# Cross-attention by autocorrelation, then attention and experts: low halves of Q and K and the division's products on GpSimd, other small work in other units of the loop

## What was changed

Six things move. The low halves of Q and K of batch i+2 are made by GpSimd, behind the masks of units 4 and 6. The two products of the softmax's division are made by GpSimd, behind the mask of unit 5. The seven steps of the choice of an expert, spread over units 1 to 4 of VectorE, stand all in unit 1. The two reciprocals, one each in units 3 and 4 ahead of the row maximum, stand in unit 4 ahead of and behind it. On GpSimd the token scales go from unit 1 to unit 3, and the residual half of the rows to be sorted goes from unit 3 to unit 1. The rotation gets one wait, since the low half now reads `qk` on another engine.

```diff
         def rows_due(i, u, par):
-            if u == 3 and has(i) and has(i - 2):
+            if u == 1 and has(i) and has(i - 2):
                 yield i - 2, par
...
+        def low_half(eng, b, n, high, done):
+            wait(eng, stack_in[b % 2], 256 * (b // 2))
+            eng.wait_ge(high, b + 1)
+            eng.tensor_tensor(parts[:, b % 2, n, 1, :], qk[:], parts[:, b % 2, n, 0, :], ALU.subtract).then_inc(done, 1)
+
+        def normalize(eng, b, c):
+            eng.wait_ge(parts_in, 8 * b + 8)
+            eng.wait_ge(rec_ok, 2 * b + c + 1)
+            wait(eng, fin_pe, b)
+            of = slice(P * c, P * c + P)
+            eng.tensor_tensor(attnT[:, of], numer[:, of], denom[:, of], ALU.mult).then_inc(attn_ok, 1)
...
         # GpSimd, unit u of step i
                     if has(i):
                         mask(pool, UNITS * i + u, u)
-                    if u == (1 if has(i) else 0) and has(i + 3):
+                    if u == (3 if has(i) else 0) and has(i + 3):
                         token_scales(pool, i + 3)
                     if u == 2 and has(i) and has(i + 2):
                         latent_scales(pool, i + 2)
+                    if u == 4 and has(i) and has(i + 2):
+                        low_half(pool, i + 2, 0, q_hi, q_ok)
+                    if u == 6 and has(i) and has(i + 2):
+                        low_half(pool, i + 2, 1, k_hi, k_ok)
+                    if u == 5 and has(i - 1) and has(i):
+                        for c in range(2):
+                            normalize(pool, i - 1, c)
...
         # VectorE, rotate
             dve.wait_ge(tmp, b + 1)
+            if b > 1:
+                dve.wait_ge(*((k_ok, b) if filled is q_pe else (q_ok, b + 1)))
             dve.tensor_tensor(qk[:], rope[:, 0:T], rope[:, T:2 * T], ALU.add).then_inc(total, 1)
...
         # VectorE, unit u of step i
-                    if u == 4 and has(i) and has(i + 2):
-                        low_half(dve, i + 2, 0, q_hi, q_ok)
-                    if u == 6 and has(i) and has(i + 2):
-                        low_half(dve, i + 2, 1, k_hi, k_ok)
...
+                    if u == 1 and has(i) and has(i - 2):
+                        for step in range(CHOICES):
+                            choose(dve, i - 2, step)
                     if has(i - 1) and has(i) and 1 <= u <= 4:
-                        if has(i - 2):
-                            choose(dve, i - 2, 2 * u - 2)
-                        if u >= 3:
-                            sums_inverse(dve, i - 1, u - 3)
-                        if has(i - 2) and 2 * u - 1 < CHOICES:
-                            choose(dve, i - 2, 2 * u - 1)
-                    if u == 5 and has(i - 1) and has(i):
-                        for c in range(2):
-                            normalize(dve, i - 1, c)
+                        if u == 4:
+                            sums_inverse(dve, i - 1, 0)
                     if u == 6 and has(i - 1) and has(i):
                         second_residual(dve, i - 1)
                     if u >= 2 and has(i + 1):
                         row_max(dve, i + 1, 1 - par, u - 2)
+                    if u == 4 and has(i - 1) and has(i):
+                        sums_inverse(dve, i - 1, 1)
```

More of the change, by code:

```diff
@@ L1182, in sums_inverse @@
             dve.reciprocal(denom[:, P * c:P * c + P], denom[:, P * c:P * c + P]).then_inc(rec_ok, 1)
[L1184 to L1190, removed]
         def last_normalized(dve, n):
```

## What the kernel has to compute

```python
# x: (8, 256, 128); xn = rmsnorm(layernorm(x), norm1_w)
q = (xn @ Wq.T).reshape(b, t, 16, 8).transpose(0, 2, 1, 3)
latent = layernorm(xn @ Wdkv.T, ln_g, ln_b)                 # 64 wide
k = (latent @ Wuk.T).reshape(b, t, 16, 8).transpose(0, 2, 1, 3)
v = (latent @ Wuv.T).reshape(b, t, 16, 8).transpose(0, 2, 1, 3)
q, k = apply_rope(q), apply_rope(k)
scores = where(causal, einsum('bhqd,bhkd->bhqk', q, k) / sqrt(8), -inf)
attn = softmax(scores, axis=-1)
y = einsum('bhqk,bhkd->bhqd', attn, v).transpose(0, 2, 1, 3).reshape(b, t, 128) @ Wo.T
x2 = layernorm(x) + y
...
top = argmax(rmsnorm(x2, norm2_w) @ gate_w.T + gate_b)      # one of 4 experts, each 128 -> 512 -> 128
```

## Baseline

| | |
|---|---|
| median of 3 runs | 319.61 us (315.74 to 319.81) |
| profiled execution, time and span | 318.44 us, 316.4 us |
| PE busy | 256.6 us, 81% |
| DVE busy | 185.9 us, 59% |
| ACT busy | 148.0 us, 47% |
| POOL busy | 161.1 us, 51% |
| granted TensorE clock, mean | 0.884 |
| granted clock in 40 slices of 7.9 us | 9999985785569999999955799999999776999998 |

### Its profile

How to read it: one execution, slowest core, us unless ns; L and a number is a source line. 1 busy time by engine, 2 the same in 40 slices (tenths; PEclk the granted TensorE clock), 3 DMA queues, 4 the chain that set the end, 5 groups by cost and what they waited for, 6 DMA issues and landing times. The chain is left out here.

```text
span 316.4 us, 6251 instructions
## 1 busy us (share of the span) xinstructions
PE 256.6 (81%) x1914; PEld 148.5 (47%) x1914; DVE 185.9 (59%) x523; ACT 148.0 (47%) x352; POOL 161.1 (51%) x341
## 2 busy tenths in 40 slices
PE   2839867769799988978799989888897657899892
PEld 2414346522444544544344444544444323698792
DVE  2754905539357496686664397495773644475461
ACT  1021112321635858948714766956759620344330
POOL 8369604220523624836713843836557652176574
PEclk9999985785569999999955799999999776999998
DMA  7920040021001101012011001102000061423220
GB/s 254 386 91 1 0 113 8 12 65 40 19 0 35 36 14 43 16 33 68 3 33 37 34 10 42 54 25 58 20 4 34 20 249 36 115 88 87 86 65 20
DMA packets 19169, 18.60 MB, mean 59 GB/s; under 512 B 2737, under 2 KB 16561, under 8 KB 19009
## 3 DMA queue, kind: packets, MB, share of 16 engines
q1 hardware_dynamic: 15744, 10.22, 11.5%
q10 hardware_dynamic: 2016, 4.83, 4.2%
q0 software_dynamic: 1376, 3.16, 2.9%
HBM read 8.77 MB, written 5.34 MB: 45 GB/s over the span
## 5 line engine op out<-in xcount | busy, mean ns | idle before, releaser
L652 POOL TENSOR_SCALAR_AFFINE_SELECT arena<-arena 128x256 f32<-128x256 f32 x128 | 50.4, 420 | 79.2 <-ACT arena L526 79.1
L1210 DVE TENSOR_REDUCE mx<-PS 128x4 f32<-128x1024 f32 (+1 forms) x48 | 58.3, 1215 | 35.3 <-PE PS L835 34.8
L526 ACT ACTIVATE arena<-PS 128x768 f32<-128x768 f32 x64 | 51.5, 808 | 34.7 <-PE PS L800 34.0
L814 PE MATMUL PS<-arena,vst 128*64 128x256 f32 (+1 forms) x512 | 60.9, 364 | 4.7 <-POOL arena L652 4.7
L814 PEld LDWEIGHTS PS<-arena,vst 128*64 128x64 f32 x512 | 33.3, 146 | 29.7 <-issue 12.1
L1109 PE MATMUL PS<-second,vst 128*128 x152 | 31.7, 297 | 0.0
L832 PE MATMUL PS<-ks,qs 32*128 32x256 f16 (+1 forms) x256 | 21.0, 267 | 10.9 <-DVE mx L1210 7.9
L770 POOL DMA_INDIRECT out<-vst,where x19 | 18.8, 991 | 14.8 <-DVE vst L1480 10.0
L835 PE MATMUL PS<-causal,identb 128*128 128x256 bf16 (+1 forms) x96 | 25.2, 349 | 0.0
L800 PE MATMUL PS<-qs,ks 33*128 33x256 f16 (+1 forms) x256 | 23.2, 262 | 1.8 <-DMA qs<-mneg 1.0
L941 PE MATMUL PS<-fx,w 128*128 128x512 f32 x40 | 23.2, 736 | 0.0
(11 more groups left out here) (199 smaller groups left out, 479.9 us busy)
## 6 DMA issues: line engine op xcount, KB each, us to landing
vst<-sorted_rows SPq DMA_DIRECT2D x19, 128.5 KB, 2.0
qs<-parts SPq DMA_DIRECT2D x64, 32.0 KB
ks<-parts SPq DMA_DIRECT2D x60, 32.0 KB
sorted_rows<-blank SPq DMA_DIRECT2D x4, 385.5 KB, 4.5
w<-pack ACTq DMA_DIRECT2D x1, 1040.5 KB, 9.7
X<-x SPq DMA_DIRECT2D x4, 256.0 KB, 8.5
second<-pack ACTq DMA_DIRECT2D x4, 256.0 KB, 10.6
w<-pack ACTq DMA_DIRECT2D x1, 674.0 KB, 7.4
```

Source lines behind the costliest of these rows:

```text
L526: act.activation(probs[:, u % RING, :].rearrange("p (j c) -> p j c", j=2), EX[u % 2], ACT.Exp, scale=SCALE).then_inc(exp_ok, 1)
L652: pool.affine_select(out=blocks, in_=blocks, compare_op=ALU.is_ge, fill=0.0, base=0, pattern=[[0, 2], [1, P]], channel_multiplier=-1).then ...
L814: ins = pe.matmul(weighted(b)[SIDE * j:SIDE * j + SIDE, u // 4, at:T], vst[:, par, key, h, :], probs[:, u % RING, (T + P) * j + first:(T + ...
L1210: dve.tensor_reduce(mx[:, par, of_tile, 2 * slot:2 * slot + 2 * heads].rearrange("p (m j) -> p m j", j=2), max_banks(b, v).rearrange("p j ...
```

## Expected

In the batch loop TensorE, in order and almost always busy, was taken to be stretched by waits for VectorE. Sum: 319.6 - 6 (maximum) + 2 (late K) - 2 (clock) = 313.6 us, with 307 to 320 holding it 8 times in 10.

## Measured

The edit saved 1.5% of the run time.

| | before | after |
|---|---|---|
| median, 20 runs each | 318.39 us | 315.61 us |
| lowest to highest | 314.43 to 328.45 us | 310.62 to 330.37 us |
| ratio, 95% interval | | 0.9845 (0.9805 to 0.9886) |
| profiled execution, time and span | 318.44 us, 316.4 us | 317.5 us, 315.8 us |
| mean granted clock in it | 0.884 | 0.882 |

The ratio leaves disturbed executions out, so it lies under the quotient of the two medians (0.991). The changed kernel is faster by 1.6%, and its executions spread more than those of before: mean granted clock and time go together, from 310.62 us at 0.917 to 330.37 us at 0.833.

What follows compares the result with a forecast made beforehand.

Steps and rivals of the forecast that it cites:

- The wait ahead of the row maximum: Units 3 and 4: taking the 0.94 us reciprocal and choice steps from ahead of the maximum gains about 1 us a batch, 6 us.
- The cost of a later low half: Q's low half comes some 0.8 us later, behind unit 4's mask, delaying the stacking queue; 2 us taken back for late K.
- GpSimd's prices: About 1.1 us for each 256-wide low half and for the two products on GpSimd, 3.3 us a batch.
- The way to the other side: Later low halves delay stacked Q and K by over 2 us in six batches, TensorE's clock falls once more: about 324 us.
- The masks: On GpSimd, which mostly waits for the exponentials there, the masks should hold despite 3.3 us a batch of added work.
- The clock: A likely milder fall of the granted clock near 158 to 182 us, at 0.5 to 0.7 after two TensorE stalls, gives 2 us.

## Afterwards

### Why the time fell, and why by so little

**The main cause.** The change got 1.6% (ratio 0.9845) because two of its parts gave more than that and the other two took a good part of it back. The gain is the new order on VectorE (the choice of an expert all in unit 1, the two reciprocals on both sides of unit 4's row maximum) together with the exchange on GpSimd (token scales in unit 3, rows in unit 1). With these alone and nothing moved to GpSimd the kernel took 308.07 us against 320.00 us for the kernel before on the same chip (ratio 0.9659, 0.9598 to 0.9721). The kernel before took 316.31 us in another group, and against that it would be 2.6%, so the gain is 2.6 to 3.4%. The order alone gave 1.0% (ratio 0.9896), the exchange alone 1.5% (0.9853). Most of the gain is TensorE's clock. Before, TensorE stood 1.31 us for the rotation behind late latents and 1.41 us for a row maximum within 3 us, and its granted clock was 0.50 (1.2 instead of 2.4 GHz) for the next 20 us; with both parts the same stretch ran at 1.00. In these 20 us TensorE did 111 matmuls before and 166 with both parts; the 55 more are worth 6.6 us at the latter rate, an estimate from these counts. Five steps of the loop took 103.9 instead of 113.4 us, and 8.2 of these 9.5 us lie in the two steps around the fall (21.72 and 21.34 against 23.12 and 28.15 us). In the six executions of that kernel the mean granted clock was 0.893 to 0.919, in the eleven of the kernel before beside it 0.835 to 0.879.

The loss comes with the two moves to GpSimd at once: five steps took 107.0 and 111.1 us in two profiles of the changed kernel. In every profiled kernel with both moves GpSimd stood idle 2.6 to 3.0 us ahead of its first scatter of rows; in the changed kernel TensorE then waited 1.5 to 1.95 us for a mask, and the clock fell again. With the low halves alone on GpSimd, or the products alone, that idle time was 0.21 us and the loop of the profiled execution had no fall. Their medians were 309.91 and 309.43 us (ratios 0.9746 and 0.9812), but the low halves' kernel ranged from 306.95 to 321.34 us, and how much of the loss a single move brings is not settled by these ratios.

**The wait ahead of the row maximum, forecast to give 1 us a step: right in kind, too large.** The wait fell from 0.98 to 0.27 us. With the order on VectorE alone the first two full steps went from 19.96 and 20.71 to 19.25 and 20.34 us: 0.7 and 0.4 us, not 1 us. With the whole change the steps at full clock moved by +0.22, +0.12 and -0.22 us, so of this gain nothing was left at full clock. What was left out is that the reciprocal does not vanish: it moved to just ahead of the rotation of K, and TensorE's transposes of the maxima now wait 0.82 us for it instead of 0.24 us. Moving it once more, behind the rotation, took this wait away and put one of 1.0 us in its place, TensorE's projection waiting for the product on GpSimd; the ratio was 0.9855 (0.9801 to 0.9909), against 0.9907 (0.9865 to 0.9949) for the changed kernel beside it.

**The cost of a later low half, forecast as 2 us for K's late arrival: in the first two steps, and nil over the loop when alone.** The waits for K's stacking rose by only 0.7 us in 130 us. The first two steps did get longer (20.18 and 20.79 us with the low halves on GpSimd, 19.16 and 20.35 us without), which is what ate the gain of the new order there. But later ones were shorter (20.90 against 21.72 us, 21.00 against 21.34 us), for a reason that no run shows, and the sums are equal, 103.8 and 103.9 us. GpSimd's prices were set too high as well: 0.67 us for a low half and 0.9 us for the two products, where 1.1 us had been put for either. The way to the other side, with K late by over 2 us in each batch and 324 us in all, did not come. A kernel beyond 324 us did (below), but the two falls of its clock lie behind a wait for a maximum and one for the rotation, not for K.

**The masks, forecast to hold since GpSimd mostly waits for the exponentials: held but for one place, and that place cost most.** GpSimd's share of idle time had been taken as room for the moved work, and it says nothing of a single hole of 3.0 us ahead of a scatter, behind which the masks of two units queue and TensorE waits 1.95 us for one.

**The clock, forecast to give 2 us by a milder fall: the largest term, and set as a small one.** In two profiles of the changed kernel the loop's low stretches came to 14 us and 3 us, where they had been 20 us. One kernel showed the other side: with the moves to GpSimd but neither order nor exchange it took 326.79 us (ratio 1.037), with low stretches of 17 and 14 us. The Trainium skill says that a clock gate halves TensorE's clock when the engine has been little busy ("TensorE: Matmul & The Clock Gate", section "What's actually happening"). The traces agree in part. 0.50 and 1.00 are the only levels that the stretches settle at. In eleven profiles of the kernels told of here TensorE's matmuls had twelve waits of 1.2 to 1.95 us between 95 and 230 us, and ten of them were followed by a fall within 3 us. The three profiled kernels without a fall there (order and exchange with nothing moved, with the low halves moved, with the products moved) had no wait above 0.84 us. But a wait does not decide it alone. Waits of 1.41 us (at 191 us in the kernel of 326.79 us) and of 1.40 us (at 155 us with the exchange alone) were followed by none, and four of the thirteen falls came behind shorter waits; two of these, at 176 us in the first profile of the changed kernel and at 196 us with the order on VectorE alone, have no wait above 0.71 us within 9 us ahead of them.

**The time.** 313.6 us was forecast with 307 to 320; 315.61 us was measured beside 318.39 us for the kernel before. That the sum came out near is in part luck: a gain by the clock that was set too small and a loss by GpSimd's idle time that was not foreseen nearly made up for each other, and the 1 us a step that was to bring most of the gain did not show at full clock.

**What stays open.** What the 2.6 to 3.0 us ahead of the first scatter are. They were there in all five profiles with both moves (2.61 to 3.00 us) and in none of the six with one or none (0.20 to 0.21 us), and they are charged to nothing that the profile shows; no run varied the number or the kind of GpSimd's instructions by itself. How long a low stretch lasts also differs between executions of one kernel (310.62 to 330.37 us for the changed one), and no run here sets that length. And whether the exchange does anything for the changed kernel is open: with it undone the ratio was 0.992 (0.9853 to 0.9987), against 0.9845 and 0.9907 with it, each measured apart from the first.

### What to carry to other kernels

A wait of one or two microseconds on TensorE can have two prices: itself, and the clock behind it, here 20 us at half speed in the kernel before. Not every such wait has the second price, so look for the waits just ahead of where the granted clock falls, and mend those first. A change of many parts that moves little is best taken apart: here two parts gave about 3% and the other two took some 2% of it back. Work that is moved out from ahead of one reader lands ahead of another: find who reads next behind the new place.

### What the hardware showed that was not expected

- The clock fell behind a single wait: TensorE busy 0.51 of 2 us, then 0.50 granted from 151 to 155 us; in another kernel one wait of 1.22 us at 176.7 us was followed by 0.50 from about 179 to 192 us. In that same kernel a wait of 1.40 us at 155 us was followed by no fall.
- GpSimd stood idle 3.00 us ahead of its first scatter of rows, once in an execution, and only where both moves had put 26 more instructions on it (367 against 341); with 353 and 355 it did not, and at its other scatters in the loop the idle time was 0.2 to 0.3 us.
